# Last normalisation per tile behind the quantised product, logits with loaded weights, mixing onto rows held in eight banks

### What does this kernel compute?

```python
q1 = fake_quant(x1, x1_scale, x1_zp); q2 = fake_quant(x2, x2_scale, x2_zp)
y = jnp.matmul(q1, q2)            # added to the residual row x
xn = _layernorm(x)
# mixing (four streams n of 256 columns, tokens t): the logits are
# rms-normalised xn times W_res (16 rows), W_pre (4), W_post (4), plus bases
Z = logits / tau
for _ in range(50):               # sinkhorn_log
    u = -logsumexp(Z + v[..., None, :], axis=-1)
    v = -logsumexp(Z + u[..., :, None], axis=-2)
H = exp(Z + u[..., :, None] + v[..., None, :])   # gated with the identity
# out row i = x row i + post_i * branch(sum_n pre_n xn_n) + sum_n H[i, n] xn_n
```

### What does the change do?

The last normalisation goes tile by tile: DVE computes scales and the normalised row of tile t-1 behind the combination of tile t, ACT takes a root for each tile and copies the turned rows out. `clip` runs four tiles ahead and GpSimd's column term waits for an earlier step. The logits are made in three groups (tiles 0 to 3, 4 to 6, 7) with the padded matrices of 24 weights loaded and the turned rows streamed, in four groups of columns of the array; they are copied, turned back, and the four parts are summed. The last tile's turned row is copied half by ACT and half by DVE. In the mixing TensorE copies the residual rows into eight PSUM banks with the identity, when the last loop of iterations has begun, and then adds the diagonal products there; each product waits for its own diagonal; ACT copies the sums back. In the last tile DVE does three rows and TensorE one.

```diff
+        COLS = 4
+        PAD = P // COLS
+        LG_GROUPS = ((0, QT), (QT, NT - 1), (NT - 1, NT))
+        xT = nc.alloc_sbuf_tensor_at("d_xT", [P, KT, S], F32, offset=top - 4 * D * 4)
+        lt = nc.alloc_sbuf_tensor_at("d_lt", [P, TOK], F32, offset=top - 5 * D * 4)
+        wT = sb("d_wT", [P, KT, PAD])
...
+        logits_ps = (psL[:], psL[:], psM[:, 1, 0:HALF])
+        turned_ps = (psB32[:], psL[:], psM[:, 1, HALF:D])
...
             def turn_x(t):
                 pe.wait_ge(x_normed, t + 1)
                 if t == 0:
-                    pe.wait_ge(w_kept, 1)
-                elif t <= QT:
+                    pe.wait_ge(w_kept, 2)
+                elif t < NT - 2:
                     pe.wait_ge(x_kept, t)
-                elif t == QT + 1:
+                elif t == NT - 2:
                     pe.wait_ge(resid, NT - 1)
                 else:
                     pe.wait_ge(x_kept, t - 1)
@@ -1350,12 +1361,30 @@
                     last = pe.transpose(psX(t)[:, k, :], XN[:, t, k * P:(k + 1) * P], ident[:])
                 last.then_inc(x_turned, 1)
 
-            def logits(t):
-                pe.wait_ge(x_kept, t + 1)
-                for k in range(KT):
-                    last = pe.matmul(logits_ps[:, t, :], xT[:, t % 2, k, :], wT[:, k, :], start=(k == 0),
-                                     stop=(k == KT - 1))
+            def logits(g):
+                a, z = LG_GROUPS[g]
+                pe.wait_ge(x_kept, z)
+                if g == 1:
+                    pe.wait_ge(logits_kept, 1)
+                elif g == 2:
+                    pe.wait_ge(x_kept_low, 1)
+                    pe.wait_ge(resid, NT)
+                first = a % QT * P
+                for i in range(KT // COLS):
+                    for q in range(COLS):
+                        k = q * (KT // COLS) + i
+                        last = pe.matmul(logits_ps[g][q * PAD:(q + 1) * PAD, 0:(z - a) * P], wT[:, k, :],
+                                         xT[:, k, first:first + (z - a) * P], start=(i == 0), stop=(i == KT // COLS - 1))
                 last.then_inc(logits_mm, 1)
+
+            def turn_logits(g):
+                a, z = LG_GROUPS[g]
+                pe.wait_ge(logits_kept, g + 1)
+                if g == 0:
+                    pe.wait_ge(q_kept, NT)
+                for t in range(a, z):
+                    last = pe.transpose(turned_ps[g][:, (t - a) * P:(t - a + 1) * P], lt[:, t * P:(t + 1) * P], ident[:])
+                last.then_inc(logits_turned, 1)
 
             with pe.Fori(0, NT // 2 - 1) as j:
...
             for t in range(NT):
                 if 1 < t + 1 < NT:
                     turn_q(t + 1)
-                if t == QT + 1:
-                    turn_x(0)
-                elif t == QT + 2:
-                    logits(1)
-                    turn_x(2)
-                elif t == QT + 3:
-                    logits(3)
-                    turn_x(4)
-                    turn_x(5)
                 product_q(t)
-                if t == QT + 1:
+                if t == NT - 2:
                     logits(0)
-                    turn_x(1)
-                elif t == QT + 2:
-                    logits(2)
-                    turn_x(3)
-            logits(4)
-            logits(5)
-            turn_x(6)
-            turn_x(7)
-            logits(6)
-            logits(7)
+                elif t == NT - 1:
+                    turn_logits(0)
+                if t >= 2:
+                    turn_x(t - 2)
+            turn_x(NT - 2)
+            logits(1)
+            turn_x(NT - 1)
+            turn_logits(1)
+            logits(2)
+            turn_logits(2)
 
         @block.scalar
...
-            def std_q(g):
-                a, z = GROUPS_LN[g]
-                act.wait_ge(q_moments, z)
-                act.activation(sds[:, a:z], moments[:, a:z, 1], ACT.Sqrt, bias=eps[:, 0:1]).then_inc(q_std, 1)
-
-            def normalise(t):
-                act.wait_ge(q_norm, 1 + [z > t for a, z in GROUPS_LN].index(True))
-                act.activation(XN[:, t, :], XR[:, t, :], ACT.Identity, bias=nmr[:, t:t + 1], scale=rstd[:, t:t + 1]
-                               ).then_inc(x_normed, 1)
+            def std_q(t):
+                act.wait_ge(q_moments, t + 1)
+                act.activation(sds[:, t:t + 1], moments[:, t, 1:2], ACT.Sqrt, bias=eps[:, 0:1]).then_inc(q_std, 1)
+
+            def keep_x(t):
+                act.wait_ge(x_turned, t + 1)
+                if t == QT:
+                    act.wait_ge(logits_mm, 1)
+                rows = slice(0, KT // 2 if t == NT - 1 else KT)
+                act.copy(xT[:, rows, slot(t)], psX(t)[:, rows, :]).then_inc(x_kept, 1)
+
+            def keep_logits(g):
+                a, z = LG_GROUPS[g]
+                act.wait_ge(logits_mm, g + 1)
+                act.copy(lt[:, a * P:z * P], logits_ps[g][:, 0:(z - a) * P]).then_inc(logits_kept, 1)
 
             with act.Fori(0, NT // 2 - 1) as j:
...
             for t in range(NT):
                 if 1 < t + 1 < NT:
                     keep_q(t + 1)
+                if t == NT - 1:
+                    keep_logits(0)
+                if t >= 3:
+                    keep_x(t - 3)
                 if 2 < t + 2 < NT:
                     take_off(t + 2)
                 if 3 < t + 3 < NT:
                     scale_y(t + 3)
-                if t == QT:
-                    std_q(0)
-                    normalise(0)
-                    normalise(1)
-                elif t == QT + 1:
-                    normalise(2)
-                    normalise(3)
-                elif t == QT + 2:
-                    std_q(1)
-                    normalise(4)
-                    normalise(5)
-            std_q(2)
-            act.wait_ge(q_norm, len(GROUPS_LN))
-            normalise(6)
-            normalise(7)
+                if t >= 1:
+                    std_q(t - 1)
+            keep_x(NT - 3)
+            keep_x(NT - 2)
+            std_q(NT - 1)
+            keep_logits(1)
+            keep_x(NT - 1)
+            act.wait_ge(q_inverse, 2 * NT + 2)
             act.activation(rms[:], meansq[:], ACT.Sqrt, bias=rms_eps[:, 0:1]).then_inc(q_std, 1)
 
         @block.vector
...
-            def norm_scales(g):
-                a, z = GROUPS_LN[g]
-                dve.wait_ge(q_std, g + 1)
-                dve.reciprocal(rstd[:, a:z], sds[:, a:z]).then_inc(q_inverse, 1)
-                dve.wait_ge(q_inverse, 2 * g + 1)
-                dve.scalar_tensor_tensor(out=nmr[:, a:z], in0=moments[:, a:z, 0], scalar=-1.0, in1=rstd[:, a:z],
-                                         op0=ALU.mult, op1=ALU.mult)
-                dve.tensor_tensor(meansq[:, a:z], moments[:, a:z, 1], rstd[:, a:z], ALU.mult).then_inc(q_inverse, 1)
-                dve.wait_ge(q_inverse, 2 * g + 2)
-                dve.tensor_tensor(meansq[:, a:z], meansq[:, a:z], rstd[:, a:z], ALU.mult).then_inc(q_norm, 1)
-
-            def keep_x(t):
-                dve.wait_ge(x_turned, t + 1)
-                if t >= 2:
-                    dve.wait_ge(logits_mm, t - 1)
-                dve.tensor_copy(xT[:, t % 2, :, :], psX(t)).then_inc(x_kept, 1)
+            def normalise(t):
+                dve.wait_ge(q_std, t + 1)
+                dve.reciprocal(rstd[:, t:t + 1], sds[:, t:t + 1]).then_inc(q_inverse, 1)
+                dve.wait_ge(q_inverse, 2 * t + 1)
+                dve.scalar_tensor_tensor(out=nmr[:, t:t + 1], in0=moments[:, t, 0:1], scalar=-1.0, in1=rstd[:, t:t + 1],
+                                         op0=ALU.mult, op1=ALU.mult).then_inc(q_inverse, 1)
+                dve.wait_ge(q_inverse, 2 * t + 2)
+                dve.tensor_scalar(XN[:, t, :], XR[:, t, :], rstd[:, t:t + 1], nmr[:, t:t + 1], ALU.mult, ALU.add
+                                  ).then_inc(x_normed, 1)
+
+            def sum_logits(g):
+                a, z = LG_GROUPS[g]
+                dve.wait_ge(logits_turned, g + 1)
+                parts = turned_ps[g][:, 0:(z - a) * P].rearrange("p (q c n) -> p q n c", c=COLS, n=PAD)[:, :, 0:NL, :]
+                dve.tensor_reduce(LG[:, a:z, :], parts, AX.X, ALU.add).then_inc(logits_ready, 1)
 
             with dve.Fori(0, NT // 2 - 1) as j:
...
+            dve.memset(wT[:, :, NL:PAD], 0.0).then_inc(w_kept, 1)
             dve.wait_ge(w_turned, 1)
-            dve.tensor_copy(wT[:], psT[:, 0, :, 0:NL]).then_inc(w_kept, 1)
+            dve.tensor_copy(wT[:, :, 0:NL], psT[:, 0, :, 0:NL]).then_inc(w_kept, 1)
+            clip(3)
             for t in range(NT):
-                if t == QT + 1:
-                    keep_x(0)
-                elif t == QT + 2:
-                    norm_scales(1)
-                    keep_x(2)
-                elif t == QT + 3:
-                    keep_x(4)
-                    keep_x(5)
                 combine(t)
-                if t + 3 < NT:
-                    clip(t + 3)
-                if t == QT:
-                    norm_scales(0)
-                elif t == QT + 1:
-                    keep_x(1)
```

(132 more changed lines are left out.)

### What does the profiler show before the change?

How to read it: one execution, slowest core, us unless ns; L and a number is a source line. 1 busy time by engine, 2 the same in 40 slices (tenths; PEclk the granted TensorE clock), 3 DMA queues, 4 the chain that set the end, 5 groups by cost and what they waited for, 6 DMA issues and landing times. The chain is left out here.

```text
span 1141.9 us, 21362 instructions
## 1 busy us (share of the span) xinstructions
PE 1054.3 (92%) x7633; PEld 804.5 (70%) x7640; DVE 856.3 (75%) x1888; ACT 653.1 (57%) x1112; POOL 74.6 (7%) x58
## 2 busy tenths in 40 slices
PE   6999998899999999999999999989999997879418
PEld 5878887677777777777777777757888863766217
DVE  5755444799999999999999999646744436569998
ACT  4323211598888889888888898522321326136215
POOL 1220102100000000000000000000031124000000
PEclk9999999899999999999999999998999998859859
DMA  8457878823211222222221121554240000000003
GB/s 336 143 210 260 297 211 257 304 57 71 67 48 40 59 69 69 69 64 69 69 63 41 45 65 47 204 208 130 74 161 0 0 1 1 1 1 1 1 0 147
DMA packets 55568, 112.96 MB, mean 99 GB/s; under 512 B 7724, under 2 KB 21164, under 8 KB 55388
## 3 DMA queue, kind: packets, MB, share of 16 engines
q1 hardware_dynamic: 55452, 112.26, 31.8%
q0 software_dynamic: 64, 0.00, 0.0%
HBM read 83.99 MB, written 27.26 MB: 97 GB/s over the span
## 5 line engine op out<-in xcount | busy, mean ns | idle before, releaser
L876 DVE CUSTOM_DVE_ANT_0 XS<-b_psS,b_mbias 128x1024 f32<-128x1024 f32 x256 | 311.0, 1215 | 0.9 <-PE b_psS L755 0.7
L831 ACT ACTIVATE XS<-XS,b_mins 128x1024 f32<-128x1024 f32 x256 | 295.9, 1156 | 10.9 <-DVE b_mins L876 10.4
L791 PEld LDWEIGHTS b_psT<-ident,XS 128*128 128x128 f32 x2048 | 230.5, 141 | 68.8 <-issue 50.5
L791 PE MATMUL b_psT<-ident,XS 128*128 128x128 f32 x2048 | 274.0, 277 | 1.3 <-ACT b_PT L839 1.3
L885 DVE COPY b_PT<-b_psT 128x512 f32<-128x512 f32 x256 | 176.9, 691 | 34.7 <-PE b_psT L791 33.1
L839 ACT COPY b_PT<-b_psT 128x512 f32<-128x512 f32 x256 | 149.7, 585 | 46.5 <-PE b_psT L791 38.3
L755 PE MATMUL b_psS<-XTh 128*128 128x512 f32 x512 | 157.1, 424 | 3.7 <-DVE b_mins L876 1.9
L769 PE MATMUL b_psO<-b_PT,XTh 128*32 128x256 f32 x1984 | 132.8, 385 | 0.0
L755 PEld LDWEIGHTS b_psS<-XTh 128*128 128x128 f32 x512 | 85.5, 190 | 22.5 <-DVE b_mins L876 10.3
L769 PEld LDWEIGHTS b_psO<-b_PT,XTh 128*32 128x32 f32 x1984 | 51.7, 109 | 42.1 <-issue 20.8
L1888 PE MATMUL e_psT<-XN,e_dg 128*128 x128 | 29.4, 393 | 39.1 <-DVE XR L2083 39.1
(11 more groups left out here) (225 smaller groups left out, 1638.8 us busy)
## 6 DMA issues: line engine op xcount, KB each, us to landing
XS<-in_ctx SPq DMA_DIRECT2D x16, 512.0 KB, 5.7
XTh<-QHd SPq DMA_DIRECT2D x32, 256.0 KB, 4.7
XTh<-QLd SPq DMA_DIRECT2D x32, 256.0 KB, 5.3
XS<-in_ctx_turned SPq DMA_DIRECT2D x8, 512.0 KB, 10.8
XS<-in_x SPq DMA_DIRECT2D x8, 512.0 KB, 10.4
a_wst<-in_L_xattn_w_q SPq DMA_DIRECT2D x8, 512.0 KB, 5.9
a_xn<-in_ctx_turned SPq DMA_DIRECT2D x8, 512.0 KB, 4.1
QHd<-a_oh SPq DMA_DIRECT2D x16, 256.0 KB, 5.5
```

The source lines that it names most:

```text
L791: last_t = pe.transpose(psT[:, kt, :], Pr[:, k % PR, kt * P:(kt + 1) * P], ident[:])
L831: act.activation(Pr[:, k % PR, :], Sc[:, k % 4, :], ACT.Exp, bias=mins[:, k % 4:k % 4 + 1], scale=-1.0, accum_out=sums[:, u, j:j + 1]).the ...
L876: dve.tensor_tensor_reduce(out=Sc[:, k % 4, :], in0=psS[:, k % 2, :], in1=mbias[:, qt, :], scale=1.0, scalar=3.4e38, op0=ALU.add, op1=ALU.min,
```

### What were the times without the change?

| | before |
|---|---|
| median of 3 runs | 1142.6 us |
| the profiled execution, its own time | 1143.79 us |
| its span | 1141.9 us |
| PE busy | 1054.3 us (92%) |
| DVE busy | 856.3 us (75%) |
| ACT busy | 653.1 us (57%) |
| mean granted TensorE clock | 0.96 |

### What was expected?

It took the quantised stage as a chain from engine to engine, with DVE's iterations behind it unchanged and DVE's steps setting the mixing: 1142.6 - 23 (quantised stage) - 5.5 (mixing) = 1114 us, range 1109 to 1120.

### What happened to the run time?

Run time went down by 2.6%.

The kernel after the change took 1113.72 us, the median of 4 runs (1113.21 to 1115.13), against 1143.09 us (1142.15 to 1145.04, 4 runs) for the kernel before: a ratio of 0.9738, with a 95% interval of 0.972 to 0.9756. The profiled execution after took 1113.21 us, its span is 1111.4 us.

The account below looks back on a forecast made before the run.

Parts of the forecast that it names:

- the two places where the time would go: The quantised stage up to the logits, some 23 us less, and the mixing, some 5.5 us less.
- Its reading of why the old stage was slow: Quantised stage before: a chain from engine to engine, TensorE's clock 0.82 from 959 to 996 us, mostly serial work after the eighth combine.
- four tiles wait for one group of scales: Quantised stage before, 959 to 996 us: only three more products pass, because four tiles wait for one group of scales.
- The pitch: Quantised product after: 5.3 us a tile, from 4.1 us product plus 1.07 us transposes on TensorE; eighth combine near 978 us.
- The tail: From the eighth combine to the logits: about 10 us left after the change, against 15.7 us before; logits near 988.
- the 23 us: Quantised stage: logits near 988 us instead of 1011.36, so some 23 us go, all on the path.
- The iterations: DVE's iterations from the logits on, 90.85 us busy of 93, start from the logits and don't change.
- The mixing: Last stage: DVE's steps 27 us against 33.2 before, the addition leaving DVE; gain some 5.5 us.
- My 27.5 us for TensorE: Mixing: TensorE does 60 of its 64 products, so 29.39 us become about 27.5, begun earlier.
- The other side: Quantised stage: each tile run serially, 12.4 us a tile, eighth combine at 1028, about 1165 us in all; chance of slower 0.02.

### Why was the prediction right?

It was right in the total (1114 us predicted, 1113.7 us measured) and in the two places where the time would go. Its reading of why the old stage was slow was right only in part, two terms were off in opposite directions, and the clock, which it had read off as 0.82, got no price of its own.

**The main cause** of the 29 us is the quantised stage, 23.2 us shorter (70.5 to 47.3 us): eight combines in 38.97 us in place of 54.87, and the logits 8.35 us later in place of 15.66. Of these, 16.2 us belong to the new order of the normalisation, in which a turn stands behind a product and takes a row that is already normalised, and 7.0 us to the new form of the logits. What divides them is the kernel after with the logits made as before and nothing else changed: its stage took 54.3 us. How much hangs on TensorE's order alone is shown by the kernel after with each turn moved ahead of the product: the stage took 74.7 us and the kernel 1142.0 us. That this is the time of the kernel before is chance, as that stage is 4.2 us longer than the old one and the new mixing is still 6.2 us shorter.

**What was slow before.** I wrote that four tiles wait for one group of scales. That holds for the first turned row, where TensorE stood idle 4.66 us ahead of the product of tile 5 (counted from 0). Ahead of the products of tiles 6 and 7 TensorE was mostly at work, on the turns and the narrow logits (24 columns streamed) of earlier tiles, in part at the low clock; from 959 to 996 us it was busy 29.53 of 37 us. In the tail the clock was 0.61: the last two turns took 1.97 and 1.91 us, where such a turn takes 1.07 us at the full clock, and the last 32 narrow instructions took 6.86 us, where 32 of them took 3.65 us at 995.43 us. By these rows up to 4.9 of the tail's 7.3 us are the clock (an estimate). Of the 16.2 us of the new order, 7.6 us are less waiting and about 8.7 us the same work at a higher clock, as the kernel after with the old logits shows beside the kernel before: TensorE idle 3.6 in place of 11.2 us of the stage, busy 50.7 in place of 59.4 us, clock 0.94 in place of 0.82. The pitch that was predicted also held nothing for the logits, which keep TensorE busy 19.5 us in the stage before and 5.5 us after.

**The pitch in the product.** I summed TensorE's work (4.1 us of product, 1.07 us of turn), took 5.3 us a tile, and so the eighth combine at 978. It started at 978.83, with a pitch of 5.57 us. The term had no room for a cost that I had not looked for: twice a DVE operation of 0.7 to 0.8 us took 2.85 and 2.92 us while GpSimd added the column term. With that addition cut to 32 columns the pitch fell to 4.88 us and the kernel took 1110.3 us. Without this collision the term would have been too large by 0.4 us a tile; the two errors nearly cancelled. The stage as a whole was luck of the same kind: 37 us and 10 us were expected, 38.97 and 8.35 us came.

**The tail.** I gave it about 10 us; it took 8.35. What I did not count apart is the form of the logits. With the logits as before, and all else as after, the kernel took 1121.6 us: the stage is 7.0 us longer, 3.2 of them between the combines and 3.8 in the tail, as 16 narrow instructions of a tile take 1.86 us even at the full clock (granted 1.00 from 965 to 980 us there), and the last two tiles' take 5.17 us in the tail. With the 24 weights loaded, 16 instructions of 512 columns for four tiles take 1.92 us at the full clock. Four f32 instructions of the same length in one group take 1.72 us in the branch (starts at 1055.20 and 1056.92 us in the trace before, clock 1.00), so sixteen one after another would take an estimated 6.9 us: the four column groups ran side by side, 3.6 times as fast. The Trainium skill, page "TensorE: Matmul & The Clock Gate", part "Packing small matmuls — row/col tiling", says that matmuls on different tiles of the array overlap; the trace agrees with these numbers.

**How much is overlap.** The prediction did not divide the 23 us. With all normalisations and turns moved behind the eighth product the kernel took 1124.1 us: 12.3 us of the 23.2 stay though nothing is hidden, and 10.9 us come from hiding. These shares overlap with that of the logits' form and are not to be added to it. Several parts of the change were not tried alone: that DVE and not ACT normalises, that the scales are made for each tile and not for a group, that the clipping runs four tiles ahead, that GpSimd's addition waits for an earlier step, and in the mixing that each product waits for its own diagonal and that DVE takes three rows of the last tile.

**The iterations** were to stay as they are: 93.85 us from the logits to the matrices before, 93.71 us after.

**The mixing.** I summed DVE's steps to 27 us and gave 5.5 us as the gain, as I took TensorE for about 27.5 us. DVE took 27.01 us, and TensorE and ACT's last copy were done at the same moment; the gain is 6.18 us. With the old mixing put back alone the kernel took 1119.8 us, 6.1 more (medians; in its profiled execution the stretch was 7.3 us longer, 1.1 us of it a longer wait for TensorE's first product). By DVE's rows: before, 33.19 us held 64 steps of 0.397 us (25.4), 2.80 us of waiting for TensorE (2.03 and 0.77) and so 5.0 us for eight additions; after, there are four more steps (1.6) and no addition and no wait: 5.0 + 2.8 - 1.6 = 6.2.

**What the prediction did not see in the mixing** is the clock. TensorE stood still for 39 us before the old mixing, and the granted clock was 0.50 from 1105 to 1110 us, the lower of the two levels (1.2 of 2.4 GHz); over the first 5 us of TensorE's own work there, from 1108.67 us, it was 0.69. The copies of the residual rows now run in the last 10 us of the iterations (1071.56 to 1080.48 us), and the clock is 1.00 from 1081 to 1086 us. With the copies moved early the kernel took 1115.8 us: TensorE's first 64 instructions took 16.4 us in place of 14.1. My 27.5 us for TensorE was a share of the old 29.39 us, with the slow start partly in it. With the early copies TensorE needed 28.5 us (1081.06 to 1109.58), with the late ones 26.2 us (1081.73 to 1107.90). In the kernel with the early copies the stretch from the matrices H to the end took 32.88 us, so with the slow start in full the mixing's gain would have been 3.8 us and not 6.2.

**The other side** that I named, a fully serial order at 12.4 us a tile and 1165 us in all, exists in a milder form: the turn ahead of the product gives 10.3 us a tile, 9.5 us on the mean of the seven steps against 7.8 us in the kernel before, and 1142.0 us.

### What carries over to other kernels?

Read an engine's program as a queue: ahead of every instruction that waits, ask which later one could have run, and whether the wait closes a loop through that later one. Here one exchange in TensorE's order was worth 28 us (1113.7 against 1142.0 us), as much as the whole change gained. Then look at the granted clock of the stretch: an order with fewer gaps also did the same work at a higher clock here (0.94 against 0.82), and that was half of what the order gave. Where an engine that must start fast has stood still, give it useful work just before (here the copies of the residual rows, 2 us), and when two engines share a path to memory, look for operations whose length is several times that of their twins.

### What did the runs show of the hardware?

A DVE `tensor_scalar` of 128x1024 f32 that takes 0.69 to 0.81 us took 2.85 and 2.92 us where it met a GpSimd addition of 128x1024, and GpSimd's own took up to 2.88 us in place of 2.34. Where DVE's operation started 0.05 us ahead of GpSimd's (942.90 and 962.80 us) it took 0.69 us and GpSimd's 2.88 and 2.87 us; where it started 0.03 us ahead (953.20) or 0.49 us behind (947.34), DVE's was the one that took long. In the kernel before the same kind of operation met such an addition only once with effect (0.93 us in place of 0.64, at 947.48 us). Whether they meet is a matter of order, and it was worth 4.8 us of the stage and 3.4 us of the kernel's time here.

TensorE's granted clock fell to 0.50 while it stood still before the mixing, and with the copies moved early it was 0.51 in the first 5 us of the mixing. With the copies late, 8.44 us of TensorE's work between 1070 and 1080 us at a granted clock of 0.70, it was 1.00 from 1081 to 1086 us.

A busy TensorE is not always at the full clock: in the tail of the kernel before, from 1001 to 1011.3 us, it was busy 10.25 of 10.3 us with turns and with logits of 24 streamed columns, and the granted clock was 0.50. In the kernel after with the logits as before, 24.76 of 25 us of the same kinds of work with quantised products between them (960 to 985 us) had 1.00.
